# All of x loaded at once, keys of the first eight heads completed early, and one load of keys for each chunk of heads, in a decoder layer on eight cores

## The chip, the cores and the metric

One Trainium2 chip, all 8 NeuronCores of it, no exchange between them. The metric is the time of one launch in device microseconds, that of the slowest core. Each core computes 512 rows of the output.

## What is computed

x has the shape 2 x 2048 x 512 (batch, rows, width), and the attention has 16 heads of 32. From the reference:

```python
x = x + attn(layernorm(x), W_q, W_k, W_v, W_o)
x = x + xattn(layernorm(x), ctx, ctx)
x = x + ffn(layernorm(x), weights, scale, bias)


def xattn(x, w1, w2):
    return gelu(x @ w1.T) @ w2
def attn(x, W_q, W_k, W_v, W_o):
    Q = apply_rope(proj(W_q)); K = apply_rope(proj(W_k)); V = proj(W_v)
    attn = softmax(Q @ K.T / sqrt(32))
    return (attn @ V) @ W_o.T
def ffn(x, weights, scale, bias):
    w = 2.0 * (weights >= 0) - 1
    return clip((x @ w.T) * scale + bias, -100, 100)
```

## The kernel before

A core has the 512 queries of its quarter and all 2048 rows of its batch for keys and values; its own rows come first. Products of float32 values are made as three float16 products (high x high, low x high, high x low: `SPLITS`), where a high part is a rounded copy that ScalarE writes and a low part the difference that VectorE writes. The work has two blocks: `project`, then `attend`. Every engine has its instructions in an order written out by hand, in both.

**The projection** (`project`, line 316). x comes in `NBLK` = 4 blocks of 512 rows. For a block: load (`load_x`, line 390, into one of two halves of `xin`), statistics on VectorE (`statistics`, line 443), inverse root on POOL (line 698), `shifts` (line 463) on VectorE, `normalise` (line 608) on ScalarE, transposes on PE into PSUM (`turn`, line 544, "T"), then high and low parts `xT` (`high`, `low`). `JOBS` (line 109) lists ten jobs (m, n, a): m = 1 keys or 0 queries, block n, a = 0 for heads 0 to 7 or 1 for heads 8 to 15. The queries need block 0 alone. A job is two halves of 12 matmuls on PE (`job`, line 563). ScalarE copies each half to `raw` (`evacuate`), VectorE multiplies by the cosine table of the block (`times_cos`, line 473), POOL by the sine table and adds (`rotate`, line 702), then ScalarE and VectorE make the high and low part of the pair (`high_pair`, `low_pair`) and SyncE stores them to `q_scr` or `k_scr` in DRAM (`store`, line 394). Tables `tab` have two buffers, by n % 2, and the ones of blocks 2 and 3 wait until the earlier ones are used (`load_tables`, line 382). After the jobs PE computes 16 V tiles of 12 matmuls (`values`, line 575, "V"), which ScalarE copies out (`keep`). The V weights' high part is made by ScalarE (`high_weights(2)`), their low part by VectorE (`low_weights(2, c)`, four calls in a row).

**Queries and keys** come back from DRAM in a stacked layout (`Stacks`, line 226): `qs` holds all queries, and a key buffer `ks[i]` holds one chunk of 4 heads over all 2048 rows: rows 0 to 31 high, 32 to 63 high, 64 to 95 low, row 96 ones. A load of keys is six DMAs of 256 KB (`load_keys`, line 249).

**Attention** (`attend`, line 961). The work is cut into 8 units u = (f, c): half f of the queries (256), chunk c of 4 heads, in the order of `unit` (line 118): (0,0), (0,1), (0,2), (0,3), (1,0), ... A unit has 16 steps, one for each 128 keys, 128 steps in all. A step on PE: two pairs of score products (`scores`, L1025), between them whatever `STEP_USES` has for the step, and the value products of the step before last (`values`, L1047; for some steps row sums, L1034). ScalarE takes the exponentials (L1131), POOL adds up the probabilities of 11 of 16 steps (L1259). The exponent needs each row's maximum, which is computed ahead in a second pass over the scores: a unit has 16 pairs of maxima products (`Maxima.blocks`, L281), each reduced by VectorE (`reduce`, L297), and a "turn" that puts the result into a row of `qs`. `schedule` (line 132) deals these out, one pair to a step, and the first `EARLY_TAKES` = 24 pairs behind each third of V tile 7 onward (`FIRST_MAXIMA` = 7), one for three V matmuls. So unit u's maxima run over a unit before its scores, the last at step 103. Units of keys have three buffers, `ks[u % 3]`; chunks 0 and 1 are loaded in the projection, unit 2's keys at the start of attention, and unit u's for u >= 3 when the scores of unit u - 3 are done (line 1001), 8 steps before its first maxima.

The second half of the layer (output projection "wo", context, feed forward; class `Tail`) runs for the first half of the queries at the steps of `TAIL_AT` (line 100), for the second half after step 127.

## Time and profile before

| | us |
|---|---|
| median of 3 runs | 438.13 (437.89 to 448.14) |
| the profiled execution | 435.46 |
| its span, slowest core (0) | 433.6 |
| spans of the other cores | 423.8 to 428.2 |
| start of the first step of attention, core 0 | 153.38 |

The profile is of core 0, in one execution. All later times of the trace are us from its span's start. PE is TensorE's matmuls, DVE VectorE, ACT ScalarE, POOL GpSimd, SPq the DMA issues of SyncE. A row of a timeline gives start, length, engine, line, operation, tiles with their sizes, and a count where several are merged; in brackets stands how long the engine was idle before it, and what it waited for.

### The profile page before, as it was taken

To read this page: it belongs to the slowest core of one execution; us is meant where nothing else is said; L and a number is where in the kernel's file an instruction comes from. 1 tells how busy PE (TensorE), PEld (TensorE's weight loads), DVE (VectorE), ACT (ScalarE), POOL (GpSimd) and SP (SyncE) were. 2 spreads that over 40 slices of the span, in tenths; PEclk is the share of its full clock that TensorE was granted. 3 is DMA by queue.
4 is the path that set the end of the run, shared out by engine and by line. 5 is a ranking of instruction groups with operands and counts; after the bars stand their busy time and mean duration, and the time that the engine had idled before them with its cause. 6 is when DMAs were issued, how large, how long until landed. Compare 5 with 4: busy or idle time off the path is not lost.

```text
span 433.6 us, 7299 instructions; the slowest of 8 cores (423.8 to 433.6 us)
## 1 busy us (share of the span) xinstructions
PE 385.2 (89%) x2881; PEld 167.8 (39%) x2881; DVE 297.8 (69%) x340; ACT 225.3 (52%) x385; POOL 284.0 (65%) x142
## 2 busy tenths in 40 slices
PE   0899949999599986999999989999999999887973
PEld 0445515444143442444444434434444345333341
DVE  3887666661299464677878869778689753688565
ACT  1565553513014165766766756667546668753130
POOL 1079667979302855999888879888588767845110
PEclk9988968889699998999999999999999989999798
DMA  7942479718985079091370640913700000001001
GB/s 216 318 151 98 121 157 108 221 63 111 122 120 194 0 100 224 0 130 20 53 96 2 90 57 7 127 17 54 93 2 2 0 3 2 2 0 50 0 2 48
DMA packets 18857, 34.44 MB, mean 79 GB/s; under 512 B 2219, under 2 KB 10683, under 8 KB 18184
## 3 DMA queue, kind: packets, MB, share of 16 engines
q1 hardware_dynamic: 18824, 33.98, 42.1%
q8 instruction: 23, 0.38, 0.4%
q14 instruction: 10, 0.08, 0.1%
HBM read 27.64 MB, written 6.29 MB: 78 GB/s over the span
## 4 chain that ended last, share of the span: by engine, by line
PE 35%; DVE 13%; DMA 9%; issue 3%; SPq 2%; POOL 2%; ACT 1%; DVEq 0%
PE ps L1047 9%; PE ps L1025 9%; DMA ks<-k_scr 9%; PE ps L281 8%; DVE rmax L297 3%; PE ps L1034 3%; PE ps L830 2%; SPq L256 2%; DVE aT L1185 2%; DVE rc L1180 1%; PE ps L866 1%; PE ps L1076 1%; DVE psum_d L1171 1%; DVE y L947 1%; POOL psum_p L1259 1%
## 5 line engine op out<-in xcount | busy, mean ns | idle before, releaser
L297 DVE TENSOR_REDUCE rmax<-ps 128x2 f32<-128x1024 f32 x128 | 153.7, 1222 | 66.0 <-PE ps L281 65.9
L1259 POOL TENSOR_TENSOR psum_p<-psum_p,pr 128x1024 f32<-128x1024 f32 x69 | 163.9, 2375 | 40.1 <-ACT pr L1131 35.5
L1131 ACT ACTIVATE pr<-ps 128x512 f32<-128x512 f32 x256 | 148.5, 597 | 73.5 <-PE ps L1025 68.7
L1025 PE MATMUL ps<-qs,ks 97*128 97x256 f16 x512 | 97.9, 278 | 1.2 <-POOL ones L1238 1.2
L281 PE MATMUL ps<-ks,qs 96*128 96x512 f16 x256 | 78.0, 386 | 11.5 <-DMA ks<-k_scr 9.6
L1047 PE MATMUL ps<-pr,v_all 128*32 128x256 f32 x1024 | 82.7, 395 | 0.2 <-ACT od L1109 0.2
L1025 PEld LDWEIGHTS ps<-qs,ks 97*128 97x128 f16 x512 | 39.1, 98 | 81.4 <-issue 30.3
L571 PE MATMUL ps<-xT,wkT 128*128 128x512 f16 x192 | 48.9, 414 | 0.8 <-DVE xT L471 0.7
L585 PE MATMUL ps<-wvT,xT 128*128 128x512 f16 x192 | 48.8, 399 | 0.3 <-DVE prod L482 0.3
L281 PEld LDWEIGHTS ps<-ks,qs 96*128 96x128 f16 x256 | 23.2, 99 | 25.9 <-DMA ks<-k_scr 11.2
L1047 PEld LDWEIGHTS ps<-pr,v_all 128*32 128x32 f32 x1024 | 20.3, 108 | 28.0 <-issue 20.8
L571 PEld LDWEIGHTS ps<-xT,wkT 128*128 128x128 f16 x192 | 19.5, 104 | 26.4 <-issue 11.7
L585 PEld LDWEIGHTS ps<-wvT,xT 128*128 128x128 f16 x192 | 19.4, 102 | 25.5 <-issue 8.6
L550 PE MATMUL ps<-ident,xin 128*128 128x128 f32 x64 | 13.7, 338 | 16.9 <-DVE xin L460 11.2
L708 POOL TENSOR_TENSOR prod<-raw,tab 128x1024 f32<-128x1024 f32 x10 | 23.9, 2386 | 7.1 <-issue 7.0
L635 ACT ACTIVATE v_all<-ps 128x512 f32<-128x512 f32 x16 | 9.3, 592 | 34.7 <-PE ps L585 34.6
L1259 POOL TENSOR_TENSOR psum_p<-pr 128x1024 f32<-128x1024 f32 x8 | 18.9, 2358 | 9.4 <-ACT pr L1131 9.4
L744 POOL TENSOR_SCALAR wfT<-prod 128x2048 f16<-128x2048 f32 x1 | 7.1, 7105 | 25.9 <-DMA prod<-in_wf 25.9
L1034 PE MATMUL ps<-pr,ones 128*32 128x256 f32 x296 | 23.2, 386 | 0.0
L623 ACT ACTIVATE raw<-ps 128x512 f32<-128x512 f32 x20 | 11.6, 589 | 20.6 <-PE ps L571 20.6
L711 POOL TENSOR_TENSOR prod<-prod 128x512 f32<-128x512 f32 x10 | 17.9, 1792 | 6.2 <-DVE prod L482 5.5
L487 DVE TENSOR_TENSOR pair<-prod,pair 128x1024 f16<-128x1024 f32 x10 | 15.6, 1562 | 7.3 <-ACT pair L630 7.3
(87 smaller groups left out, 362.7 us busy)
## 6 DMA issues: line engine op xcount, KB each, us to landing
ks<-k_scr SPq DMA_DIRECT2D x48, 256.0 KB, 10.2
...
xin<-in_x SPq DMA_DIRECT2D x4, 256.0 KB, 4.3
...
tab<-in_cos SPq DMA_DIRECT2D x4, 256.0 KB, 8.5
tab<-in_sin SPq DMA_DIRECT2D x4, 256.0 KB, 8.9
```

Of the source, the lines that this page charges most:

```text
L281: ins = pe.matmul(self.ring.ps[:, self.ring.bank(use) + i, :], self.stacks.qs[0:SR, f, c * HC + h, use.qt * P:(use.qt + 1) * P], self.stac ...
L297: dve.tensor_reduce(self.rmax[:, use.u % 2, use.h:use.h + 2, use.qt, use.kb], self.ring.slot(use), AX_X, ALU.max).then_inc(self.ring.freed, 1)
L487: dve.tensor_tensor(pair[:, p, 1, :, :], prod[:, p, EC:OC + 1, :], pair[:, p, 0, :, :], ALU.subtract).then_inc(plo, 1)
L571: ins = pe.matmul(ps[:, into, :], wT[m][:, r, c, col:col + P], xT[:, k, n, c, :], start=(c == 0 and i == 0), stop=(c == CH - 1 and i == 2))
L585: ins = pe.matmul(ps[:, into, :], xT[:, r, n, c, t * P:(t + 1) * P], wT[2][:, k, c, :], start=(c == 0 and j == 0), stop=(c == CH - 1 and j ...
L708: pool.tensor_tensor(prod[:, p, ES:OS + 1, :], raw[:, p, :, :], sin, ALU.mult).then_inc(sin_ok, 1)
L711: pool.tensor_tensor(prod[:, p, EC, :], prod[:, p, EC, :], prod[:, p, OS, :], ALU.subtract).then_inc(re_ok, 1)
L1025: ins = pe.matmul(ps[:, sc_bank(s, half), i * QH:(i + 1) * QH], ks[u % 3][:, h, k * P:(k + 1) * P], qs[:, f, c * HC + h, :], start=True, s ...
L1034: ins = pe.matmul(ps[h * DK:(h + 1) * DK, bank, col:col + QH], ones[:, :], p[h], start=start, stop=start, skip_group_check=True, tile_posi ...
L1047: ins = pe.matmul(ps[h * DK:(h + 1) * DK, OV, 0:QH], v_all[:, k, d0:d0 + DK], p[h], start=(k == 0), stop=(k == KT - 1), skip_group_check=T ...
L1131: act.activation(pr[:, s % NP, half, :], ps[:, sc_bank(s, half), :], ACT.Exp, scale=SM_SCALE).then_inc(ex, 1)
L1259: pool.tensor_tensor(acc, first, pr[:, s % NP, :, :].rearrange("p a n -> p (a n)"), ALU.add).then_inc(ps_p, 1)
```

## The change

- All four blocks of x are loaded at the start. Blocks 2 and 3 go into the memory of key buffer 1, which is now allocated over 128 partitions (`x_blk`), so no load of x waits for transposes.
- Jobs 6 to 9 are in another order: block 2 and block 3 for heads 0 to 7, then block 2 and block 3 for heads 8 to 15. The keys of chunks 0 and 1 are complete after job 7. All transposes of block 3 stand before the second half of job 6.
- The loads of chunks 0 and 1 stand after the store of job 7, that of chunk 1 waits for all transposes. V tiles 0 and 1 stand between jobs 8 and 9, tiles 2 and 3 after job 9.
- VectorE: statistics of block 2 ahead of a low part, the low pair of job 2 ahead of the statistics of block 3, V weights two and two.
- Maxima begin at V tile 4, and 32 pairs (two units) run among the V tiles.
- Units have a new order, (0,0), (1,0), (0,1), (0,2), (0,3), (1,1), (1,2), (1,3), and key buffers go by the chunk, `ks[c % 3]`. Each chunk is loaded once: chunk 2 at the start of attention, chunk 3 into buffer 0 when the first two units' scores are done.
- POOL writes the row of ones of buffer 0 at the start; the others get it by DMA at the start of attention.
- The first half's output projection stands at steps 94 and 98 (before 86 and 90); the inversion of units 4 and on at steps 8 and 9 of the next unit.

The diff, cut (what is left out are the same renamings at other places):

```diff
@@ constants and order @@
-    return (10, 12) if u < NU - 3 else (8, 9)
+    return (10, 12) if u < NU - 4 else (8, 9)
-FIRST_MAXIMA = 7
-EARLY_TAKES = 24
+FIRST_MAXIMA = 4
+EARLY_TAKES = 32
+LATE_WEIGHTS = 10
-TAIL_AT = {("wo", 0): (86, 90), ...
+TAIL_AT = {("wo", 0): (94, 98), ...
-JOBS = [(1, 0, 0), (1, 0, 1), (0, 0, 0), (0, 0, 1)] + [(1, n, a) for n in range(1, NBLK) for a in range(2)]
+JOBS = [(1, 0, 0), (1, 0, 1), (0, 0, 0), (0, 0, 1), (1, 1, 0), (1, 1, 1), (1, 2, 0), (1, 3, 0), (1, 2, 1), (1, 3, 1)]
+TURN_AT = {1: (4, 5, 6, 7), 2: (8, 9, 10, 11), 3: (12, 12, 13, 13)}
+EARLY_VALUES = {8: (0, 1), 9: (2, 3)}
+UNITS = ((0, 0), (1, 0), (0, 1), (0, 2), (0, 3), (1, 1), (1, 2), (1, 3))
 def unit(u):
-    return u // CH, u % CH
+    return UNITS[u]
+def unit_of(f, c):
+    return UNITS.index((f, c))
@@ Stacks @@
-        self.ks = [sb(f"ks{i}", [MR + 1, HC, S], F16) for i in range(2)]
+        self.ks_memory = [sb(f"ks{i}", [P, HC, S], F16) for i in range(2)]
+        self.ks = [memory[0:MR + 1, :, :] for memory in self.ks_memory]
     def wait_keys(self, pe, u):
-        pe.wait_ge(self.ks_in[u % 3], self.KEY_LOADS * (u // 3 + 1))
+        c = unit(u)[1]
+        pe.wait_ge(self.ks_in[c % 3], self.KEY_LOADS * (c // 3 + 1))
@@ project @@
+        x_late = stacks.ks_memory[1][:, :, :].bitcast(F32)
+        x_blk = [xin[:, 0, :, :], xin[:, 1, :, :]] + [x_late[:, 2 * i:2 * i + 2, :].rearrange("p a (b d) -> p (a b) d", d=D) for i in range(2)]
-        for n in range(NBLK):
-            halves = [("J", q, e) for q in range(NJ) if JOBS[q][1] == n for e in range(2)]
...
-        ORDER += [("V", i, 0) for i in range(KT)]
+        for q in range(NJ):
+            for e in range(2):
+                ORDER += [("T", n, c) for n, at in TURN_AT.items() for c in range(CH) if at[c] == 2 * q + e] + [("J", q, e)]
+            ORDER += [("V", i, 0) for i in EARLY_VALUES.get(q, ())]
+        ORDER += [("V", i, 0) for i in range(4, KT)]
                 def load_x(n):
-                    after(sp, turned, CH * (n - 1))
-                    sp.dma_start(xin[:, n % 2, :, :], x_t[n]).then_inc(x_in[n], 16)
+                    sp.dma_start(x_blk[n], x_t[n]).then_inc(x_in[n], 16)
...
                 load_x(2)
+                load_x(3)
                 load_weights(2)
                 store(0)
                 store(1)
-                load_x(3)
...
-                for q in range(6, NJ):
-                    store(q)
-                    if q >= NJ - 2:
-                        a = JOBS[q][2]
-                        sp.wait_ge(stored[a], STORES * NJ // 2)
-                        if a == 0:
-                            stacks.load_keys(sp, 0)
-                            stacks.load_keys(sp, 1)
+                store(6)
+                store(7)
+                for i in range(2):
+                    sp.wait_ge(stored[i], STORES * 4)
+                stacks.load_keys(sp, 0)
+                sp.wait_ge(turned, CH * NBLK)
+                stacks.load_keys(sp, 1)
+                store(8)
+                store(9)
                 load_late()
+                for i in range(2):
+                    sp.wait_ge(stored[i], STORES * 5)
...
@@ values, on PE @@
                         pe.wait_ge(evac, first_maxima - 1)
+                        pe.wait_ge(cos_ok, NJ)
@@ POOL @@
+                pool.memset(stacks.ks[0][MR:MR + 1, :, :], 1.0).then_inc(stacks.ones_ok, 1)
+                pool.wait_ge(stacks.ones_ok, 1)
                 inverse_root(0)
...
-                pool.wait_ge(ro_ok, NJ)
-                for i, keys in enumerate(stacks.ks):
-                    pool.memset(keys[MR:MR + 1, :, :], 1.0).then_inc(stacks.ones_ok, 1)
-                    pool.wait_ge(stacks.ones_ok, i + 1)
@@ attend, on SyncE @@
-                events += [(KT * (u - 2), "keys", u) for u in range(3, NU)]
+                events += [(KT * 2, "keys", 3)]
...
-                        after(sp, sc, 2 * KT * (u - 2))
+                        if u == 3:
+                            sp.wait_ge(sc, 2 * KT * 2)
                         stacks.load_keys(sp, u)
```

SyncE in the projection, where the loads of keys stand (`ks0`, `ks1` are the key buffers, `tab` the tables, `phi` and `plo` the halves of a rotated pair). Before:
```order
L388 DMA tab<-in_cos 128x512 [waits sin_ok,cos_ok]
L388 DMA tab<-in_sin 128x512
...
L401 DMA k_scr<-pair 128x512 [waits phi]
L401 DMA k_scr<-pair 128x512
L401 DMA k_scr<-pair 128x512 [waits plo]
L401 DMA k_scr<-pair 128x512
L256 DMA ks0<-k_scr 16x4x2048 [waits stored0]
L256 DMA ks0<-k_scr 16x4x2048 x5
L256 DMA ks1<-k_scr 16x4x2048 x6
L401 DMA k_scr<-pair 128x512 [waits phi]
```
The same place now:
```order
L406 DMA tab<-in_cos 128x512 [waits sin_ok,cos_ok]
L406 DMA tab<-in_sin 128x512
...
L418 DMA k_scr<-pair 128x512 [waits phi]
L418 DMA k_scr<-pair 128x512
L418 DMA k_scr<-pair 128x512 [waits plo]
L418 DMA k_scr<-pair 128x512
L271 DMA ks0<-k_scr 16x4x2048 [waits stored1,stored0]
L271 DMA ks0<-k_scr 16x4x2048 x5
L271 DMA ks1<-k_scr 16x4x2048 [waits turned]
L271 DMA ks1<-k_scr 16x4x2048 x5
L418 DMA k_scr<-pair 128x512 [waits phi]
```
The loads of `ks0` and `ks1` have moved ahead of two of the ten pairs' stores, and wait for both store semaphores and for the transposes.

VectorE in the projection, from the first V weights to the last cosine product. Before:
```order
L482 SCALAR_TENSOR_TENSOR prod<-ps,tab 128x1024 [waits plo,evac,phi,tab_in0]
L487 TENSOR_TENSOR pair<-prod,pair 128x1024 [waits phi]
L441 SCALAR_TENSOR_TENSOR wvT<-v_all,wvT 128x512 [waits w_hi] x4
L482 SCALAR_TENSOR_TENSOR prod<-ps,tab 128x1024 [waits plo,evac,phi,tab_in1]
L487 TENSOR_TENSOR pair<-prod,pair 128x1024 [waits phi]
L482 SCALAR_TENSOR_TENSOR prod<-ps,tab 128x1024 [waits plo,evac,phi,tab_in1]
L487 TENSOR_TENSOR pair<-prod,pair 128x1024 [waits phi] x2
```
Now:
```order
L501 SCALAR_TENSOR_TENSOR prod<-ps,tab 128x1024 [waits plo,evac,phi,tab_in0]
L506 TENSOR_TENSOR pair<-prod,pair 128x1024 [waits phi]
L460 SCALAR_TENSOR_TENSOR wvT<-v_all,wvT 128x512 [waits w_hi] x2
L501 SCALAR_TENSOR_TENSOR prod<-ps,tab 128x1024 [waits plo,evac,phi,tab_in1]
L506 TENSOR_TENSOR pair<-prod,pair 128x1024 [waits phi]
L460 SCALAR_TENSOR_TENSOR wvT<-v_all,wvT 128x512 [waits w_hi] x2
L501 SCALAR_TENSOR_TENSOR prod<-ps,tab 128x1024 [waits plo,evac,phi,tab_in0]
L506 TENSOR_TENSOR pair<-prod,pair 128x1024 [waits phi]
L501 SCALAR_TENSOR_TENSOR prod<-ps,tab 128x1024 [waits plo,evac,phi,tab_in1]
```
The V weights' low parts have split in two; the second two now stand behind a cosine product that waits for `tab_in1` (block 3's tables), which before stood behind all four.

TensorE where one unit's maxima end and the next unit's begin, with a key buffer's second filling (`ks0` again). Before, at step 24 of attention:
```order
L1025 MATMUL ps<-qs,ks1 128x256 [waits ex]
L1025 MATMUL ps<-qs,ks1 128x256
L281 MATMUL ps<-ks0,qs 128x512 [waits ring_freed,ks_in0]
L281 MATMUL ps<-ks0,qs 128x512
L1025 MATMUL ps<-qs,ks1 128x256 [waits ex]
L1025 MATMUL ps<-qs,ks1 128x256
L1047 MATMUL ps<-pr,v_all 32x256 [waits ex]
L1047 MATMUL ps<-pr,v_all 32x256 x3
```
Now, at step 32:
```order
L1075 MATMUL ps<-pr,v_all 32x256 [waits ex]
L1075 MATMUL ps<-pr,v_all 32x256 x3
L1053 MATMUL ps<-qs,ks1 128x256 [waits ks_in1,ex,m_in0,ks1_ones]
L1053 MATMUL ps<-qs,ks1 128x256
L297 MATMUL ps<-ks0,qs 128x512 [waits ring_freed,ks_in0]
L297 MATMUL ps<-ks0,qs 128x512
L1053 MATMUL ps<-qs,ks1 128x256 [waits ex]
L1053 MATMUL ps<-qs,ks1 128x256
```
Before, the wait for `ks_in0` stands in the middle of a unit's steps; now it stands right behind the scores of step 32, and nothing but the step's first score products lies between the two.

## Rows read from the trace of the kernel before

**Rows 1.** Stretches by window: length, busy us (instructions) of PE, PEld, DVE, ACT, POOL; PEclk, DMA share, GB/s
```profile
183.50:199.80 16.30, 16.30 (x167) 6.88 (x166) 11.86 (x12) 11.45 (x21) 15.44 (x8) 1.00 0.76 99
61.40:76.60 15.20, 14.97 (x61) 7.21 (x62) 8.82 (x9) 7.82 (x13) 10.49 (x6) 0.78 1.15 107
30.00:35.00 5.00, 5.00 (x23) 2.41 (x22) 4.97 (x12) 2.29 (x4) 4.92 (x4) 0.81 0.17 56
169.40:174.00 4.60, 4.60 (x28) 1.58 (x29) 2.63 (x3) 3.29 (x7) 0.00 (x0) 0.63 0.87 313
```

**Rows 2.** Timeline of PE, 28 to 63 us: start us, us, engine line operation [idle before]
```profile
28.93 3.31 PE L571 MATMUL ps<-xT,wqT 128*128 128x512 f16 x12
...
52.29 2.75 PE L571 MATMUL ps<-xT,wkT 128*128 128x512 f16 x12
60.07 0.45 PE L550 MATMUL ps<-ident,xin 128*128 128x128 f32 x1 [5.02 <-ACT xin L612]
...
62.45 5.28 PE L571 MATMUL ps<-xT,wkT 128*128 128x512 f16 x12
```

**Rows 3.** Timeline of all engines, 49 to 60 us, around x block 3
```profile
49.58 2.47 DVE L450 BATCH_NORM_STATS2 stat<-xin 128x6 f32<-128x512 f32 x4 [3.22 <-DMA xin<-in_x]
...
59.11 2.93 ACT L612 ACTIVATE xin<-xin,shift,rstd 128x512 f32<-128x512 f32 x4 [8.05 <-DVE shift L467]
```

**Rows 4.** Timeline of SyncE, 61 to 99 us
```profile
61.39 7.42 SPq L244 DMA_DIRECT2D qs<-q_scr  x12
...
71.18 1.22 SPq L388 DMA_DIRECT2D tab<-in_cos  x1
...
98.90 5.74 SPq L256 DMA_DIRECT2D ks<-k_scr  x12
```

**Rows 5.** DMA issues of 71 to 72 us: KB each, median us from issue to landing
```profile
tab<-in_cos SPq DMA_DIRECT2D x1, 256.0 KB, 8.5
```

**Rows 6.** Timeline of all engines, 82 to 92 us: V weights, job 8's rotation
```profile
82.51 5.71 DVE L441 SCALAR_TENSOR_TENSOR wvT<-v_all,wvT 128x512 f16<-128x512 f32 x4
...
83.81 2.65 POOL L708 TENSOR_TENSOR prod<-raw,tab 128x1024 f32<-128x1024 f32 x1
...
89.50 2.12 POOL L711 TENSOR_TENSOR prod<-prod 128x512 f32<-128x512 f32 x1 [3.03 <-DVE prod L482]
```

**Rows 7.** Timeline of PE, 89 to 152 us: V tiles and first maxima
```profile
89.50 20.92 PE L585 MATMUL ps<-wvT,xT 128*128 128x512 f16 x87 [0.27 <-DVE prod L482]
114.99 1.04 PE L281 MATMUL ps<-ks,qs 96*128 96x512 f16 x2 [4.57 <-DMA ks<-k_scr]
...
126.82 0.60 PE L281 MATMUL ps<-ks,qs 96*128 96x512 f16 x2
...
127.95 0.61 PE L281 MATMUL ps<-ks,qs 96*128 96x512 f16 x2
...
144.21 7.93 PE L585 MATMUL ps<-wvT,xT 128*128 128x512 f16 x36
```

**Rows 8.** Timeline of PE, 169 to 178 us: first steps of attention
```profile
169.37 0.60 PE L281 MATMUL ps<-ks,qs 96*128 96x512 f16 x2 [3.54 <-DMA ks<-k_scr]
...
175.91 0.39 PE L1025 MATMUL ps<-qs,ks 97*128 97x256 f16 x2
...
177.45 0.39 PE L1025 MATMUL ps<-qs,ks 97*128 97x256 f16 x2
```

**Rows 9.** Timelines of SyncE and of PE, 240 to 257 us: a later load of keys
```profile
240.31 2.66 SPq L256 DMA_DIRECT2D ks<-k_scr  x6
...
256.54 0.60 PE L281 MATMUL ps<-ks,qs 96*128 96x512 f16 x2 [1.02 <-DMA ks<-k_scr]
```

**Rows 10.** Waits of 153 to 434 us: us in total, times, longest us
```profile
PE ps L281 <- DMA ks<-k_scr: 5.0, 3, 3.5
```

**Rows 11.** Timeline of PE, 355 us: steps of attention without maxima
```profile
355.53 0.61 PE L1025 MATMUL ps<-qs,ks 97*128 97x256 f16 x4
...
356.64 0.61 PE L1025 MATMUL ps<-qs,ks 97*128 97x256 f16 x4
```

More of the change, by code:

```diff
@@ L282, in blocks @@
                             self.stacks.qs[0:SR, f, c * HC + h, use.qt * P:(use.qt + 1) * P],
-                            self.stacks.ks[use.u % 3][0:SR, h, use.kb * 512:(use.kb + 1) * 512],
+                            self.stacks.ks[c % 3][0:SR, h, use.kb * 512:(use.kb + 1) * 512],
                             start=True, stop=True)
@@ L353, in project @@
         ORDER = [("T", 0, c) for c in range(CH)]
-        for n in range(NBLK):
-            halves = [("J", q, e) for q in range(NJ) if JOBS[q][1] == n for e in range(2)]
-            ahead = [("T", n + 1, c) for c in range(CH)] if n + 1 < NBLK else []
-            at = {len(halves) - CH + c: [chunk] for c, chunk in enumerate(ahead)}
-            for i, half in enumerate(halves):
-                ORDER += at.get(i, []) + [half]
-        ORDER += [("V", i, 0) for i in range(KT)]
+        for q in range(NJ):
[3 more added lines that the diff above has]
+        ORDER += [("V", i, 0) for i in range(4, KT)]
         products = [k for k in ORDER if k[0] != "T"]
@@ L501, in _ @@
                 times_cos(1)
+                statistics(2)
                 low(1, 0)
-                statistics(2)
                 low_pair(0)
@@ L506, in _ @@
                 times_cos(2)
+                shifts(2)
                 low(1, 2)
-                shifts(2)
                 low_pair(1)
@@ L512, in _ @@
                 low(2, 0)
+                low_pair(2)
                 statistics(3)
-                low_pair(2)
                 low(2, 1)
@@ L522, in _ @@
                 low(3, 0)
+                low(3, 1)
                 low_pair(4)
-                low(3, 1)
+                low(3, 2)
+                low(3, 3)
                 times_cos(6)
-                low(3, 2)
                 low_pair(5)
-                low(3, 3)
+                low_weights(2, 0)
+                low_weights(2, 1)
                 times_cos(7)
                 low_pair(6)
-                for c in range(CH):
-                    low_weights(2, c)
+                low_weights(2, 2)
+                low_weights(2, 3)
                 times_cos(8)
@@ L611, in normalise @@
                     for t in range(TB):
-                        act.activation(xin[:, p, t, :], xin[:, p, t, :], ACT.Identity, bias=shift[:, p, t:t + 1], scale=rstd[:, p, t:t + 1]).then_inc(normed, 1)
+                        act.activation(x_blk[n][:, t, :], x_blk[n][:, t, :], ACT.Identity, bias=shift[:, p, t:t + 1], scale=rstd[:, p, t:t + 1]).then_inc(normed, 1)
                 def high(n, c):
@@ L668, in _ @@
                 high(3, 0)
+                high(3, 1)
                 high_pair(4)
                 evacuate(6, 0)
-                high(3, 1)
+                high(3, 2)
+                high(3, 3)
                 evacuate(6, 1)
-                high(3, 2)
+                high_weights(2)
                 high_pair(5)
                 evacuate(7, 0)
-                high(3, 3)
                 evacuate(7, 1)
                 high_pair(6)
-                high_weights(2)
                 evacuate(8, 0)
@@ L682, in _ @@
                 high_pair(7)
+                keep(0)
+                keep(1)
                 evacuate(9, 0)
@@ L685, in _ @@
                 high_pair(8)
-                keep(0)
+                keep(2)
+                keep(3)
                 high_pair(9)
-                for i in range(1, KT):
+                for i in range(4, KT):
                     keep(i)
-                    if i == FIRST_MAXIMA + 2:
+                    if i == LATE_WEIGHTS:
                         late.high_weights(act, prod)
@@ L974, in attend @@
         aP = sb("aP", [P, 2, CH, NQ], F16, st)
-        ones_ok, ks2_ones, sc, ex, pv, od_ok = (sem(n, st) for n in ("ones_ok", "ks2_ones", "sc", "ex", "pv", "od_ok"))
+        ones_ok, sc, ex, pv, od_ok = (sem(n, st) for n in ("ones_ok", "sc", "ex", "pv", "od_ok"))
+        ks_ones = [sem(f"ks{i}_ones", st) for i in (1, 2)]
         ps_p, ps_d, rc_ok, on_ok, a_hi, a_lo = (sem(n, st) for n in ("ps_p", "ps_d", "rc_ok", "on_ok", "a_hi", "a_lo"))
@@ L1015, in scores @@
                     if half == 0 and s == 0:
-                        pe.wait_ge(stacks.ones_ok, 2)
-                    if half == 0 and s == 2 * KT:
-                        pe.wait_ge(ks2_ones, 16)
+                        pe.wait_ge(stacks.ones_ok, 1)
+                    for i in (1, 2):
+                        if half == 0 and s == KT * unit_of(0, i):
+                            pe.wait_ge(ks_ones[i - 1], 16)
                     if half == 0 and k == 0:
@@ L1024, in scores @@
                         h = 2 * half + i
-                        ins = pe.matmul(ps[:, sc_bank(s, half), i * QH:(i + 1) * QH], ks[u % 3][:, h, k * P:(k + 1) * P],
+                        ins = pe.matmul(ps[:, sc_bank(s, half), i * QH:(i + 1) * QH], ks[c % 3][:, h, k * P:(k + 1) * P],
                                         qs[:, f, c * HC + h, :], start=True, stop=True)
```

20 lines of the change are left out of this document (10 added, 10 removed).

## The prediction

> **What bounds the kernel now.** I read the windows first, then the timelines stretch by stretch, then the waits. In a unit of attention PE is busy for the whole of its stretch at granted clock 1.00, with POOL next at 15.44 of 16.30 us [rows 1]: what PE loses there, the kernel loses. In the projection PE has two holes. The first is 5.02 us before the transposes of x block 3 [rows 2]: VectorE had to wait 3.22 us for that block, the shift came late and ScalarE normalised only at 59.11 [rows 3]. The 12 matmuls behind the hole took 5.28 us instead of 2.75 [rows 2]. The second is 4.57 us before the first maxima at 114.99, for keys whose loads were issued from 98.90 on [rows 4, 7]. A third, 3.54 us, stands at step 8 of attention, for the third chunk's keys [rows 8].
>
> **The projection up to the first maxima.** x block 3 is now there early, and VectorE's low pair stands ahead of its statistics. They can start some 2 us before 49.58, and the shift no longer has a low pair and its wait in one line behind a late start; I put the normalising at 54.5 to 55.5 instead of 59.11 (an estimate: the statistics' 2 us, and 2 for the pair that now goes ahead), so 4 us earlier, and the next job half starts near 58.5 instead of 62.45. If the clock stays up, another 2.5 us of the slow 12 matmuls go. Job 7 (which is now block 3, heads 0 to 7) would then end near 70, where before the same four halves ended at 77.
>
> But job 7 now needs block 3's tables, which only job 8 needed before, and their load still stands behind the 12 query loads. Those ran from 61.39, the DMA engines were full until 76.6 at 107 GB/s [rows 1, 4], and the table issued at 71.18 landed 8.5 us later [rows 5], at 79.7. The query loads wait for job 3's stores; these should come 4 us earlier with the pair that goes ahead, so they start at 57.4, the tables are issued at about 67.3 and land at 67.3 + 8.5 = 75.8. Until then POOL can't begin job 7's rotation and VectorE can't take its cosine product, and behind that product VectorE holds a low pair and the second half of the V weights (2 x 5.71 / 4 = 2.9 [rows 6]). Product and pair are as large as what the reduction does in 1.13 [rows 7], so V tile 0 can start at 75.8 + 2.3 + 2.9 = 81, and PE, done with job 8 near 75, gets a new hole of some 6 us.
> The keys' chain from 75.8: before, from the first operation of job 8's rotation at 83.81 over the pair's high and low part and their stores to the issue of the key loads at 98.90 it took 15.1 us, of which 3.03 were a wait for the cosine product [rows 4, 6], so 12.1. The loads are issued at 87.9. From first issue to release took 114.99 - 98.90 = 16.1 us [rows 4, 7], with the other chunk's loads queued behind as now. First maxima at 87.9 + 16.1 = 104.0, instead of 114.99: **-11.0**. PE has V tiles 0 to 3 and job 9 to do from 81 on, 72 matmuls of 0.22 to 0.26, and is ready at 97 to 100: it waits again. Bounds of this term: if the tables hold nothing, the loads start near 83 and the maxima at 99 (-16); if the tables land at 79.7 as before, at 107.5 (-7.5).
>
> **From the first maxima to attention.** The V tiles that stand dense after the maxima are now four (48 matmuls) instead of three (36, 7.93 us [rows 7]): +2.6. Eight more pairs of maxima stand among the V tiles, and with them 24 V matmuls that ran ahead of the maxima before; a slot of one pair and three V matmuls takes 127.95 - 126.82 = 1.13 us, VectorE's reduction being the slower part [rows 7]: +9.0. Sum **+11.6**. Attention so begins where it did, within a few us. The key memset that left POOL's end and the one at its start (POOL idle there until the first statistics) cost nothing; the cover of the one at the start is the 8 us or so in which x block 0 lands.
>
> **Attention.** (a) Unit 2's maxima take chunk 1, which is there; the third chunk is needed at step 16, over 20 us after its issue. The hole at step 8 goes: 3.54 us idle, and 1.6 of slow clock (169.37 to 175.91 is 6.54 us for three steps less their first product; three steps of 1.54 [rows 8], less 0.23, with 0.43 of row sums and 0.11 of a turn are 4.9; the granted clock of 169.4 to 174 was 0.63 [rows 1]): **-5.1**.
> (b) Chunk 3 goes into buffer 0, in which chunk 0 is used by units 0 and 1. SyncE waits for 64 score halves, the end of step 31. Unit 4's maxima, the first of chunk 3, stand in step 32. A load of six DMAs took 256.54 - 240.31 = 16.2 us from first issue to PE's release [rows 9]. Before, such a load had 8 steps to hide in, and 1.02 us stuck out [rows 9]; now PE has only a value product and one pair of scores left, 0.8 us. A wait of **15.4**, then slow clock as after the other holes: 1.6 (step 8) to 4.3 (the first hole: 2.5 for the 12 matmuls and some 1.8 for the transposes ahead); I take 1.6, the hole in attention being the nearest. Behind that wait on PE stand all later scores, value products and maxima; ScalarE, VectorE and POOL run dry, and PE can't use the slack that they gain. **+17.0**, bounds 16.5 and 19.7.
> (c) The other key waits of this stage, 5.0 - 3.54 = 1.5 us [rows 10], go with their loads: **-1.5**.
> (d) The last maxima are out at step 95 instead of 103. A step without them takes PE 1.11 us [rows 11] instead of 1.54: 8 x 0.43 = 3.4 saved if PE alone sets it, nothing if POOL does, which is close behind [rows 1]. **-2.5**. The output product of the first half now stands 3 steps behind its low part instead of 8; I count nothing, up to +1.
> (e) Of 36 key-load DMAs in this stage 24 go; nothing else of DMA is waited for here.
>
> **The sum.** -11.0 + 11.6 - 5.1 + 17.0 - 1.5 - 2.5 = +8.5 us on the profiled execution's 435.46 (span 433.6 and 1.9 around it): 444.0. That execution lies 2.7 under the median of the runs shown, 438.13; on their scale it is 446.6. A measurement here tells some 2% from no change, so 429.4 and 446.9 are the marks: the forecast is slower by 1.9%, just inside.
>
> **The rivals.**
> A, the tables hold nothing: they land before 71, the first maxima come at 99. For it: in the 4 us before the queries the DMA engines are now free of x block 3. Against it: the tables are queued behind the queries whatever came before [rows 4]. 5 us less: 441.6.
> B, the key wait of step 32 is largely hidden or short, and the projection keeps its gain: six DMAs alone on idle queues land in 9 us rather than 16 and the first maxima come at 97. For it: six loads with nothing else took as long as six with twelve queued, so the rate may be the memory's. That is also against it: no load of six in the trace was under 15 us. 8.5 - 7 - 7 = -5.5: 433, not slower than before. It decides from a load of 8 us or less.
> C, slower by over 2%: the tables land as late as before, at 79.7, since SyncE reaches them only when the cosine and sine products of job 5 are done, and the DMA rate, not the issue time, sets the landing. Every later link (cosine product, V weights, rotation, keys) moves by 4 us, and each us of landing past 76 is a us of the kernel: +4, 450.6. For it: the queries' 15 us of full DMA engines [rows 1]. Against it: those start 4 us sooner as well.
> D, slower clock where the work is denser. With PE full the granted clock fell to 0.81 [rows 1], and 12 matmuls took 3.31 instead of 2.75 us [rows 2], 0.047 each. If the 48 dense V matmuls at the stage's end run so, where 36 ran at full clock before, that adds 48 x 0.047 = 2.3: 448.9. Against it: before them VectorE now paces PE for 36 us.
> The Trainium skill, "TensorE: Matmul & The Clock Gate", Part 1, states this as a current limit that takes a whole die to 13/16 of its clock while three or more of its cores run dense matmuls. The 0.81 of the trace agrees with that figure; by the rule, closing the projection's holes brings the limit on sooner, and rival D is what it would cost here.
>
> **How the numbers follow.** The forecast 0.45 (443 to 450 by the bounds of its terms; 0.2 of its 0.45 lie over the upper mark), A 0.19, B 0.06, C 0.2, D 0.1. Slower by over 2%: 0.2 + C's 0.2 + half of D = 0.45. Faster by over 2% would need 429 or less, some 4 us beyond B: 0.03. Within 2%: 0.52. The range from 439 to 452 leaves out B and the far ends of C.
>
> **What would show it.** In the profile after: PE's wait for keys in its first maxima product of step 32, 14 to 16 us long, and a granted clock near one half behind it; this is the step of which I am surest. No key wait before it in attention. The first maxima at 101 to 107, with a PE wait for keys ahead of them; a PE hole of 4 to 7 us before V tile 0, released by VectorE, with the cosine product of job 7 released by the tables. The hole before x block 3 under 2 us. Attention's start within 4 us of 153.4. The prediction is wrong if the load in step 32 lands in under 10 us, if V tile 0 doesn't wait, or if the time is under 439 or over 452.

## Result and profile after

The changed kernel took 460.92 us (median of 4 runs, 459.11 to 463.98), the kernel before in the same comparison 442.66 (437.89 to 448.14); the ratio is 1.053, with an interval from 1.046 to 1.061. The forecast, 446.6 with a range to 452, was too low by 14 us. The numbers can only be understood with this: in some executions the granted clock of a pair of cores stays at 0.81 for well over 100 us, and in this comparison most cores of the changed kernel had that; where stages are compared below, they are medians over the cores whose mean granted clock was above 0.93.

The profiled execution took 460.09 us, its slowest core was 4 (span 458.2). Timeline of PE on it (start, length, engine, line, tiles, count, in brackets idle time and releaser):

```profile
85.01 8.79 PE L607 MATMUL ps<-wvT,xT 128*128 128x512 f16 x24 [6.09 <-DVE wvT L460]
93.62 6.47 PE L592 MATMUL ps<-xT,wkT 128*128 128x512 f16 x24
99.92 7.26 PE L607 MATMUL ps<-wvT,xT 128*128 128x512 f16 x27
107.05 0.70 PE L297 MATMUL ps<-ks,qs 96*128 96x512 f16 x2
107.58 0.96 PE L607 MATMUL ps<-wvT,xT 128*128 128x512 f16 x3
108.36 0.70 PE L297 MATMUL ps<-ks,qs 96*128 96x512 f16 x2
...
149.74 12.78 PE L607 MATMUL ps<-wvT,xT 128*128 128x512 f16 x48
163.71 0.42 PE L1053 MATMUL ps<-qs,ks 97*128 97x256 f16 x2 [1.20 <-POOL ones L1266]
...
223.72 0.39 PE L1053 MATMUL ps<-qs,ks 97*128 97x256 f16 x2
238.30 1.04 PE L297 MATMUL ps<-ks,qs 96*128 96x512 f16 x2 [14.20 <-DMA ks<-k_scr]
239.13 0.63 PE L1053 MATMUL ps<-qs,ks 97*128 97x256 f16 x2
```

Against [rows 7], which is core 0, the first maxima stand at 107.05 instead of 114.99, and PE does not wait for keys ahead of them. A slot of one pair and three V products takes 108.36 - 107.05 = 1.31 us, where it took 1.13. Step 32 has the forecast wait, 14.20 us. SyncE's issues of the same core, and three windows (columns as in [rows 1]):

```profile
67.49 1.57 SPq L406 DMA_DIRECT2D tab<-in_cos  x1
69.11 0.50 SPq L406 DMA_DIRECT2D tab<-in_sin  x1
...
90.61 5.74 SPq L271 DMA_DIRECT2D ks<-k_scr  x12
...
223.25 2.69 SPq L271 DMA_DIRECT2D ks<-k_scr  x6
```

```profile
25.00:60.00 35.00, 34.58 (x152) 17.41 (x150) 25.27 (x37) 20.74 (x34) 27.95 (x18) 0.81 0.54 148
120.00:150.00 30.00, 29.76 (x115) 11.97 (x112) 27.58 (x26) 7.27 (x8) 8.51 (x2) 0.81 0.29 91
...
230.00:240.00 10.00, 1.70 (x8) 0.64 (x12) 0.55 (x1) 0.20 (x1) 0.00 (x0) 0.50 0.68 78
```

The hole of [rows 2] before x block 3 is gone on this core (2.43 us are left on core 0 in `after_again`, below), but PE works at 0.81 in both of the first windows. In the wait of step 32 the clock falls to 0.50; around the shorter hole at step 8 it had been 0.63 [rows 1].

The same kernel ran once more beside others (`after_again`), with all eight cores of the profiled execution above 0.93. Its core 0, timeline of PE, then of ScalarE, then of SyncE, and two windows:

```profile
107.24 1.03 PE L297 MATMUL ps<-ks,qs 96*128 96x512 f16 x2 [3.74 <-DMA ks<-k_scr]
...
109.35 1.06 PE L297 MATMUL ps<-ks,qs 96*128 96x512 f16 x2
...
111.48 1.06 PE L297 MATMUL ps<-ks,qs 96*128 96x512 f16 x2
...
113.36 0.60 PE L297 MATMUL ps<-ks,qs 96*128 96x512 f16 x2
...
146.15 10.53 PE L607 MATMUL ps<-wvT,xT 128*128 128x512 f16 x48
157.96 0.38 PE L1053 MATMUL ps<-qs,ks 97*128 97x256 f16 x2 [1.29 <-POOL ones L1266]
...
160.16 0.27 PE L307 MATMUL ps<-ident,m 128*8 128x128 f32 x1 [0.52 <-DVE rmax L313]
...
161.30 0.60 PE L297 MATMUL ps<-ks,qs 96*128 96x512 f16 x2 [0.42 <-DVE rmax L313]
...
178.44 0.61 PE L1053 MATMUL ps<-qs,ks 97*128 97x256 f16 x2 [3.29 <-ACT pr L1159]
...
233.86 1.03 PE L297 MATMUL ps<-ks,qs 96*128 96x512 f16 x2 [14.39 <-DMA ks<-k_scr]
```

```profile
175.91 0.46 ACT L794 ACTIVATE ctxT<-ctxT_raw 128x308 f16<-128x308 f32 x1 [3.01 <-DMA fbi<-in_fbias]
```

```profile
68.28 1.29 SPq L406 DMA_DIRECT2D tab<-in_cos  x1
69.62 0.50 SPq L406 DMA_DIRECT2D tab<-in_sin  x1
...
90.71 6.81 SPq L271 DMA_DIRECT2D ks<-k_scr  x12
...
158.84 2.93 SPq L271 DMA_DIRECT2D ks<-k_scr  x6
...
163.40 0.43 SPq L789 DMA_DIRECT2D fbi<-in_fbias  x1
```

```profile
120.00:150.00 30.00, 29.07 (x132) 11.26 (x130) 27.55 (x27) 7.89 (x9) 11.18 (x2) 1.00 0.29 91
...
175.00:180.00 5.00, 1.71 (x15) 0.70 (x18) 1.23 (x1) 3.89 (x8) 1.06 (x1) 0.79 0.60 218
```

Here is the wait that the prediction did not have: ScalarE stands 3.01 us for the bias, whose load is issued behind the third chunk's six key loads, and PE stands 3.29 us behind ScalarE, in step 10; the old hole was in step 8. ScalarE's wait for the bias was in the kernel before too (its core 0), behind PE's wait for keys and 0.44 us long:

```profile
171.27 0.46 ACT L771 ACTIVATE ctxT<-ctxT_raw 128x308 f16<-128x308 f32 x1 [0.44 <-DMA fbi<-in_fbias]
```

Stage lengths of all kernels, in us. Stages end where PE starts a step's first score product (the score products, four a step, were counted in the timeline); each start is the median over the cores above 0.93 of the profiled execution, and lengths are differences of these. The last column is the median span of all such cores in all runs, with their number.

| kernel | to first maxima | to attention | steps 0-16 | 16-32 | 32-48 | 48-96 | 96-104 | 104-end | cores | spans of all runs |
|---|---|---|---|---|---|---|---|---|---|---|
| before | 112.2 | 38.2 | 30.7 | 28.5 | 28.4 | 91.0 | 16.7 | 81.9 | 8 | 427.2 (170) |
| after_again | 106.4 | 50.3 | 33.2 | 28.3 | 44.5 | 89.5 | 13.7 | 82.2 | 8 | 447.7 (28) |
| fourth | 104.7 | 49.9 | 35.8 | 29.7 | 28.3 | 89.6 | 15.0 | 82.8 | 6 | 436.3 (20) |
| x_once | 109.5 | 38.6 | 30.9 | 28.4 | 28.3 | 90.4 | 16.2 | 80.6 | 8 | 424.5 (24) |
| tab | 108.4 | 49.9 | 32.4 | 28.3 | 43.9 | 89.6 | 14.2 | 82.0 | 4 | 450.0 (16) |
| t24 | 105.5 | 47.1 | 33.7 | 28.3 | 28.3 | 87.6 | 18.8 | 81.6 | 4 | 430.9 (24) |
| jobs | 110.9 | 36.4 | 31.2 | 28.7 | 28.5 | 90.8 | 16.9 | 82.1 | 8 | 425.1 (32) |
| keys1 | 111.3 | 38.8 | 31.7 | 28.3 | 28.4 | 87.6 | 18.8 | 84.0 | 6 | 428.5 (16) |
| fm7 | 109.9 | 40.1 | 32.7 | 28.3 | 44.9 | 89.6 | 13.5 | 81.9 | 8 | 441.6 (38) |
| fourth_ctx | 106.6 | 49.5 | 36.2 | 30.1 | 28.0 | 89.8 | 14.8 | 81.9 | 8 | 436.4 (30) |
| keys1_ctx | 109.8 | 38.8 | 25.7 | 29.1 | 28.3 | 87.5 | 19.1 | 82.3 | 2 | 422.5 (28) |
| after_ctx | 107.1 | 50.1 | 28.1 | 29.1 | 45.2 | 89.5 | 13.5 | 82.0 | 6 | 443.7 (42) |
| best | 110.0 | 36.4 | 26.8 | 28.7 | 28.3 | 87.5 | 19.4 | 83.2 | 8 | 419.5 (47) |

On like cores, then, the changed kernel is 447.7 - 427.2 = 20.5 us longer, 4.8%: the lower clock is not what made it slower.

### The profile page after: what moved, and what is told of

It reads as the page before. It is cut to its first block, busy times and chain, and to the rows that moved or that the text cites. A ratio compares the mean times of both kernels' runs of the same rounds, so it can differ in the third digit from the quotient of the medians.

```text
span 458.2 us, 7275 instructions; the slowest of 8 cores (447.7 to 458.2 us)
## 1 busy us (share of the span) xinstructions
PE 403.6 (88%) x2881; PEld 174.0 (38%) x2881; DVE 301.0 (66%) x340; ACT 225.7 (49%) x385; POOL 276.6 (60%) x141
## 4 chain that ended last, share of the span: by engine, by line
PE 35%; DVE 13%; DMA 6%; issue 4%; POOL 3%; ACT 2%; SPq 2%; DVEq 0%; ACTq 0%; POOLq 0%
PE ps L1075 10%; PE ps L1053 9%; PE ps L297 7%; PE ps L1062 4%; DVE rmax L313 3%; DMA fbi<-in_fbias 3%; DMA ks<-k_scr 3%; POOL psum_p L1287 2%; DVE aT L1213 2%; PE ps L853 2%; PE ps L889 2%; DVE rc L1208 2%; DVE psum_d L1199 1%; DVE y L970 1%; SPq L271 1%
## 5 line engine op out<-in xcount | busy, mean ns | idle before, releaser
L313 DVE TENSOR_REDUCE rmax<-ps 128x2 f32<-128x1024 f32 x128 | 155.3, 1223 | 69.8 <-PE ps L297 67.6
L1053 PE MATMUL ps<-qs,ks 97*128 97x256 f16 x512 | 99.4, 283 | 2.2 <-POOL ones L1266 1.2
L297 PE MATMUL ps<-ks,qs 96*128 96x512 f16 x256 | 82.1, 404 | 16.9 <-DMA ks<-k_scr 14.2
L1075 PE MATMUL ps<-pr,v_all 128*32 128x256 f32 x1024 | 84.9, 405 | 0.2 <-ACT od L1137 0.2
L607 PE MATMUL ps<-wvT,xT 128*128 128x512 f16 x192 | 58.6, 451 | 6.1 <-DVE wvT L460 6.1
L592 PE MATMUL ps<-xT,wkT 128*128 128x512 f16 x192 | 51.2, 430 | 0.7 <-DVE xT L490 0.7
L297 PEld LDWEIGHTS ps<-ks,qs 96*128 96x128 f16 x256 | 25.0, 102 | 32.9 <-DMA ks<-k_scr 14.9
L1287 POOL TENSOR_TENSOR psum_p<-pr 128x1024 f32<-128x1024 f32 x8 | 18.8, 2355 | 28.7 <-ACT pr L1159 28.7
L607 PEld LDWEIGHTS ps<-wvT,xT 128*128 128x128 f16 x192 | 21.4, 112 | 37.3 <-issue 30.6
L1075 PEld LDWEIGHTS ps<-pr,v_all 128*32 128x32 f32 x1024 | 20.6, 109 | 28.9 <-issue 22.1
L592 PEld LDWEIGHTS ps<-xT,wkT 128*128 128x128 f16 x192 | 20.5, 107 | 28.0 <-issue 23.1
L501 DVE SCALAR_TENSOR_TENSOR prod<-ps,tab 128x1024 f32<-128x1024 f32 x10 | 12.2, 1221 | 23.4 <-ACT raw L645 19.4
L506 DVE TENSOR_TENSOR pair<-prod,pair 128x1024 f16<-128x1024 f32 x10 | 17.7, 1771 | 5.4 <-ACT pair L652 5.4
```

The lines of the kernel that those rows point to most:

```text
L297: ins = pe.matmul(self.ring.ps[:, self.ring.bank(use) + i, :], self.stacks.qs[0:SR, f, c * HC + h, use.qt * P:(use.qt + 1) * P], self.stac ...
L313: dve.tensor_reduce(self.rmax[:, use.u % 2, use.h:use.h + 2, use.qt, use.kb], self.ring.slot(use), AX_X, ALU.max).then_inc(self.ring.freed, 1)
L506: dve.tensor_tensor(pair[:, p, 1, :, :], prod[:, p, EC:OC + 1, :], pair[:, p, 0, :, :], ALU.subtract).then_inc(plo, 1)
L592: ins = pe.matmul(ps[:, into, :], wT[m][:, r, c, col:col + P], xT[:, k, n, c, :], start=(c == 0 and i == 0), stop=(c == CH - 1 and i == 2))
L607: ins = pe.matmul(ps[:, into, :], xT[:, r, n, c, t * P:(t + 1) * P], wT[2][:, k, c, :], start=(c == 0 and j == 0), stop=(c == CH - 1 and j ...
L1053: ins = pe.matmul(ps[:, sc_bank(s, half), i * QH:(i + 1) * QH], ks[c % 3][:, h, k * P:(k + 1) * P], qs[:, f, c * HC + h, :], start=True, s ...
```

## Experiments

**x_once: the kernel before, with x loaded at once.**

```diff
-                    after(sp, turned, CH * (n - 1))
-                    sp.dma_start(xin[:, n % 2, :, :], x_t[n])
+                    sp.dma_start(x_blk[n], x_t[n])
```

> The kernel before with only one part of the change: all blocks of x are loaded at once. Theory 1 (what failed in the forecast is the clock: where the projection's holes are closed the granted clock stays at 0.81 and the matmuls take 3.3 us for 12 instead of 2.75): the 5.02 us hole before block 3 goes, the granted clock of 40 to 80 us falls from about 0.9 to 0.81 on most cores, the time moves by less than 3 us from the kernel before. Rival (the hole was simply lost time): first maxima and end 4 to 8 us earlier, 430 to 434.

Measured: 424.5 on cores above 0.93, against 427.2. The clock did not fall: core 0 was granted 1.00, 0.95 and 0.97 in 25 to 40, 40 to 60 and 60 to 80 us. Its PE timeline:

```profile
56.22 0.30 PE L552 MATMUL ps<-ident,ks 128*128 128x128 f32 x1 [2.00 <-ACT ks L614]
...
108.50 1.04 PE L282 MATMUL ps<-ks,qs 96*128 96x512 f16 x2 [6.42 <-DMA ks<-k_scr]
```

The clock step of theory 1 did not come about; the rival holds in kind, with half its size. The hole shrank from 5.02 [rows 2] to 2.00 us, and PE, earlier now, waits longer for the keys, 6.42 against 4.57 [rows 7].

**fourth: unit 4 reads chunk 3 from a memory of its own** (16 KB in each partition, which four tensors of the tail use from step 94 on).

```diff
+def buffer_of(u):
+    return 3 if u == 4 else unit(u)[1] % 3
-                events += [(KT * 2, "keys", 3)]
+                events += [(1, "keys", 4), (KT * 2, "keys", 3)]
```

> Unit 4 alone reads the fourth chunk's keys from a memory of its own (that of four tail tensors), loaded at the start of attention; nothing else changes. Theory 1 (the wait at step 32 is 14 to 15.5 us of pure loss, and PE had no slack to use it): the wait goes, the slow clock behind it too, 15 to 18 us less than the changed kernel, some 444. Rival (behind that wait the other engines or the ring are late as well, so that much of it stays as another wait): less than 8 us come back, 453 or more.

Measured: median 454.17 of 6 runs (lowest 446.78), 436.3 on cores above 0.93. Steps 32 to 48 are back at 28.3 us, some 16 less; so the wait was pure loss. But steps 0 to 32 took 65.5 instead of 61.5: six more loads now stand ahead of the row of unit 1, and PE waited for that row at step 16, 1.75 us on core 0; what made the rest of the 4.0 us was not followed up. Theory 1 holds for the wait; 447.7 - 436.3 = 11.4 us came back, not 15 to 18.

**t24: 24 pairs of maxima among the V tiles.**

```diff
-EARLY_TAKES = 32
+EARLY_TAKES = 24
```

> The changed kernel with 24 instead of 32 pairs of maxima among the V tiles, so that each unit's maxima come 8 steps later, as before the change. Theory 1 (the key load of six DMAs needs some 16 us, of which 8 steps hide 14): the wait at the fourth chunk's first maxima, now in step 40, is 1 to 3 us instead of 14 to 15.4; 12 to 15 us less than the changed kernel, some 447, and attention starts 5 to 8 us earlier with 8 slots fewer, while the last maxima end at step 103. Rival (the eight slots ahead of attention were free, beside the V matmuls): attention starts no earlier, the gain is 8 to 11.

Measured: median 449.13, 430.9 on cores above 0.93, 17 us under the changed kernel, more than the 12 to 15 expected. In step 40 PE does not wait for keys at all, where 1 to 3 us were expected: on core 2 the load was issued at 213.03 and step 40 began at 227.84, so 14.8 us were enough. Attention starts 4.1 us earlier (152.6 against 156.7), a little less than theory 1 had it.

**tab: the tables of block 3 ahead of the queries.**

```diff
+                store(4)
+                load_tables(3)
+                store(5)
                 for i in range(2):
                     sp.wait_ge(stored[i], STORES * 2)
                 stacks.load_queries(sp)
-                store(4)
-                load_tables(3)
-                store(5)
```

> The changed kernel with the tables of x block 3 (and two stores) ahead of the twelve query loads. Theory 1 (tables behind the queries hold job 7, and with it V tile 0 and the keys): the hole before V tile 0 (4.3 to 7.3 us) shrinks under 1.5 us, the key loads are issued some 5 us earlier, first maxima some 4 us earlier, end 3 to 6 us earlier, some 456. Rival (what holes are closed is paid back by the clock, or the queries' later load delays the key loads): the hole goes, the end moves by less than 2 us.

Measured: 468.04 us (ratio 1.084, 1.079 to 1.089, most cores near 0.90), 450.0 on cores above 0.93, 2.3 more than the changed kernel. Core 4, SyncE, VectorE and PE:

```profile
65.22 0.45 SPq L406 DMA_DIRECT2D tab<-in_sin  x1
...
73.76 6.42 SPq L260 DMA_DIRECT2D qs<-q_scr  x12
...
94.53 5.73 SPq L271 DMA_DIRECT2D ks<-k_scr  x12
```

```profile
72.76 4.52 DVE L460 SCALAR_TENSOR_TENSOR wvT<-v_all,wvT 128x512 f16<-128x512 f32 x2
...
79.47 3.41 DVE L460 SCALAR_TENSOR_TENSOR wvT<-v_all,wvT 128x512 f16<-128x512 f32 x2
```

```profile
82.94 3.60 PE L607 MATMUL ps<-wvT,xT 128*128 128x512 f16 x8 [5.30 <-DVE wvT L460]
...
109.19 1.03 PE L297 MATMUL ps<-ks,qs 96*128 96x512 f16 x2 [7.98 <-DMA ks<-k_scr]
```

Nothing waits for the tables here, and yet V tile 0 starts only 1.2 us earlier (83.2 against 84.4, medians over the cores above 0.93): VectorE's own queue holds it, its V weights taking 4.52 + 3.41 us. The queries now stand ahead of the last stores before the key loads, which are issued at 94.53. Both theories missed: the hole stayed, and the end came 2.3 us later.

**jobs: the new projection with attention as before**, and **fm7: the changed kernel with the first maxima at tile 7.** Both have `FIRST_MAXIMA = 7`; jobs has besides `EARLY_TAKES = 24`, `ks[u % 3]` and the old order of units.

> The changed kernel's projection (x at once, the order of jobs and V tiles, V weights in parts, early key loads) with attention as before: 24 pairs of maxima among the V tiles from tile 7 on, the units in the old order, keys loaded for each unit. Theory 2 (the projection's new order brings forward what PE doesn't wait for long, and its gain is only what the first maxima's wait for keys was, 3 to 5 us; the loss of the changed kernel comes from attention and from the eight more pairs): first maxima at 108 to 112 on cores whose clock stays full, end 0 to 5 us before the kernel before, and a projection clocked at 0.81 no more often than there. Rival (the new projection itself draws the stretch of 0.81 that lasts from 25 or 80 us to about 175 or 220 us in the changed kernel): mean clock near 0.90 on a die or more in most runs, and 12 to 18 us more on those cores.

> The changed kernel with the first maxima among V tile 7 on instead of 4, still 32 pairs. Theory 2 (from V tile 4 on VectorE's 1.13 us per pair and, at a clock of 0.81, PE's 1.31 us set the time, so 36 V products moved ahead of the maxima fill the wait for keys and shorten what follows): first maxima 5 to 8 us later, attention 2 to 4 us earlier on cores at full clock, no earlier on cores at 0.81. Rival (the early start of the maxima is worth what it cost to build): attention starts 4 us or more later than in the changed kernel.

Measured: jobs 430.01 us, ratio 0.985 (0.973 to 0.997), no core of 32 near 0.90, first maxima at 110.9: theory 2. Its 425.1 on cores above 0.93 is no better than the 424.5 of x_once, so the new order of jobs and key loads brought nothing that the earlier loads of x had not. fm7 447.95, ratio 1.024 (1.013 to 1.035), first maxima 3.5 us later (5 to 8 expected) and attention 6.7 us earlier (2 to 4 expected) than in the changed kernel: theory 2 in direction. The two split the time between first maxima and attention: from jobs to fm7, eight pairs more, +3.7 us; from fm7 to the changed kernel, start at tile 4, +10.2.

**keys1: the kernel before with the new units and one load per chunk; keys1_ctx: the same with the context loaded first.**

```diff
-                events = [(-1, "keys", 2), (0, "late", 0),
+                events = [(-1, "keys", 2), (-2, "late", 0),
```

> The kernel before with the attention part of the change alone, except its number of early pairs: the units' order, each chunk's keys loaded once, the first half's output product at steps 94 and 98. Theory 2 (a load of six DMAs needs 16 us from SyncE's wait to PE's release, 8 steps hide 14 of it; the hole at step 8 goes, but ScalarE then waits 1 to 5 us for the context's loads at step 8): key wait of 1 to 3 us in step 40, none in step 8, steps 8 to 16 no shorter than 15 us; the end 0 to 4 us before the kernel before. Rival (the order of the units itself costs, by the tail or the ring): 3 us or more after it.

> keys1 (the kernel before with the new order of units and each chunk's keys loaded once) with the five loads of the context and the bias ahead of the third chunk's six key loads instead of behind them. Theory 3 (the 3.3 us hole at step 8 is PE waiting for ScalarE, ScalarE for the bias behind the keys; the third chunk isn't needed until step 24): the hole goes, steps 8 to 16 take 14.3 to 15 instead of 19.3 us, 4 to 5 us less than keys1 on cores at full clock (some 424 instead of 428.5). Rival (a next wait stands right behind it, as the row of maxima did when the conversion was moved to step 24): steps 8 to 24 as long as in keys1.

Measured: keys1 median 454.94 of 4 runs, half of its cores below 0.93, and 428.5 on the others; keys1_ctx 439.43, and 422.5. ScalarE in keys1 (core 0), then in keys1_ctx (core 4):

```profile
166.97 0.46 ACT L778 ACTIVATE ctxT<-ctxT_raw 128x308 f16<-128x308 f32 x1 [3.38 <-DMA fbi<-in_fbias]
```

```profile
162.13 0.45 ACT L778 ACTIVATE ctxT<-ctxT_raw 128x308 f16<-128x308 f32 x1
```

In keys1 steps 0 to 16 take 31.7 us, 1.0 more than before although no product of them waits for keys; in keys1_ctx 25.7, 5.0 less than before (two cores). Theory 2 was right on what took the hole's place, not on the end, which came 1.3 us after the kernel before and not 0 to 4 ahead of it, nor on step 40: it waits for keys in neither. Theory 3 holds: 6.0 us less than keys1.

**after_ctx: the same edit in the changed kernel; fourth_ctx: fourth with the conversion moved to step 24 instead.**

> The changed kernel with one edit: the five loads of the context and the bias ahead of the third chunk's key loads. Theory 3 (what took the place of the hole at step 8 is ScalarE's wait for the bias, 1 to 5 us, and steps 8 to 16 took 19.6 to 21.4 us on cores at full clock where 14.7 are work): steps 8 to 16 take under 16 us, spans of 442 to 445 on cores at full clock instead of 447.7. Rival (the third chunk's keys, needed at step 16 here and not at 24, or the row of unit 1, then come late by as much as was gained): steps 8 to 24 as long as before, spans of 447 or more.

> As fourth, with the conversion of the context (ScalarE at step 8, POOL at step 10) moved to steps 24 and 26. Theory 2 (with no wait for keys in step 8 any more PE, ScalarE and POOL reach the context's loads early and wait 2.3 to 5.1 us for them): that wait goes, steps 8 to 16 take 14.3 to 15 us, 3 to 5 us less than fourth on cores at full clock. Rival (ScalarE's wait is slack): the same as fourth within 1 us.

Measured: after_ctx 453.56 us, ratio 1.015 (0.999 to 1.031), 443.7 on cores above 0.93, steps 0 to 16 in 28.1 instead of 33.2: theory 3. fourth_ctx 443.51 us, and 436.4: no gain. PE on its core 0:

```profile
191.84 0.61 PE L1058 MATMUL ps<-qs,ks 97*128 97x256 f16 x2 [9.48 <-DMA qs<-mrow]
```

The rival holds by its number, for another reason: behind ScalarE's wait stood the row of unit 1, queued behind twelve key loads and five others. Moving the consumer exposed it. Moving the loads did not in after_ctx, but there six key loads fewer stand ahead of the row as well, so the two runs don't differ in that alone.

**after_again: the changed kernel, beside keys1_ctx and best.**

> The changed kernel itself once more, beside the others on one chip. Theory 3 (on cores at full clock it takes 21 us more than the kernel before: 16 in step 32, about 11 from first maxima to attention, 5 to 7 given back by earlier first maxima, 4 by the last 48 steps; the stretch at 0.81 adds 5 to 10 on the cores that it meets): spans of 447 to 450 on cores with a mean clock over 0.93 and 450 to 460 on those near 0.90. Rival (the whole excess is the clock's): cores over 0.93 at 435 or less.

Measured: 455.66 us, ratio 1.029 (1.021 to 1.037) to a kernel before whose runs all had cores near 0.91 (442.66). 28 of 32 cores were above 0.93, with a median of 447.7: theory 3.

**best: jobs, new units, chunk 3 in its own memory loaded at step 16, context first.**

```diff
+                events = [(-1, "keys", 2), (-2, "late", 0), ...]
+                events += [(KT, "keys", 4), (KT * 2, "keys", 3)]
```

> The changed kernel's projection with the first maxima at V tile 7 and 24 pairs there (as jobs), the new order of units, each chunk's keys loaded once and the fourth chunk in a memory of its own loaded at step 16, the context ahead of the third chunk's keys. Theory 3: no hole over 1 us in attention before step 104; spans of 419 to 422 on cores at full clock, 5 us under jobs, 3% under the kernel before. Rival (one transfer or another is always late at the start of attention): 424 or more, as jobs.

Measured: median 437.72 of 7 runs (lowest 427.43) beside 442.66 of the kernel before (lowest 440.39). On cores above 0.93 the span is 419.5 against 427.2, 1.8% less. That is the span that theory 3 gave, but not its 3%, nor its absence of holes: one wait, for the row of unit 1, is left on five of the eight cores of the profiled execution, longest on core 7:

```profile
177.30 0.61 PE L1058 MATMUL ps<-qs,ks 97*128 97x256 f16 x2 [5.21 <-DMA qs<-mrow]
```

## Why the prediction was wrong

By its terms, with the medians of before and after_again: the sum said +8.5, the cores show 448.2 - 427.6 = +20.6 (differences of unrounded lengths). Two steps failed: the first maxima, read from one core, and hole (a), behind which another wait stood.

- **First maxima, -11.0: -5.8.** On core 0, the one that was read, the number came out in the first profile: 104.53, against 104.0 forecast. That was luck in part. At 0.81 PE reached its first maxima there without a wait (row below), and in after_again core 0 has 107.24. The miss of 5.2 us has two halves. Core 0 was the slowest before, and its first maxima stood 2.8 us behind the median of the eight: the term was read from the outlier. After, the median is 106.4 and not 104.0, the other 2.4 us. Here the tables came later than forecast. The working took 67.3 + 8.5 = 75.8 us, for the cosine table alone; on core 0 of after_again that table was issued at 68.28, the sine table 1.3 us behind it, and POOL could start on the sine table only at 78.34 (row in the last section; the median of the cores is 77.5). From there to the first key load the chain took 90.71 - 78.34 = 12.4 us, as forecast (12.1), and from the first key load to the release 16.5 (16.1 forecast). The hole before V tile 0 was as forecast, 6.09 us (some 6), but its cause only half right: tab shows that VectorE's V weights hold V tile 0 almost as long without the wait for the tables.

```profile
104.53 0.70 PE L297 MATMUL ps<-ks,qs 96*128 96x512 f16 x2
```

- **First maxima to attention, +11.6: +12.1.** This term was right. Its 9.0 for eight slots and 2.6 for twelve more dense products count the same work as the two runs above, which only divide it otherwise. Eight pairs more cost 3.7 us (jobs to fm7), since each also takes three V products with it: 8 x 1.13 less 24 x 0.22 is 3.8. The start at tile 4 costs 10.2 (fm7 to the changed kernel): all 36 products of tiles 4 to 6 move behind it, 36 x 0.22 = 7.9. In their place PE waits for keys ahead of the first maxima (3.74 us above), and slow clock follows that wait (0.50 granted from 107.2 to 112 us): the first three slots took 2.11, 2.13 and 1.88 us, where 1.13 is usual, which accounts for the rest. (The kernel before had such a wait and two such slots too, so they drop out of the +12.1.) So the earlier start loses 6.7 us by attention's start, as fm7 shows.
- **(a) The hole at step 8, -5.1: +2.5 in steps 0 to 16.** This is the step that failed most, 7.6 us. The prediction did not ask what stood behind the hole. ScalarE's wait for the bias was there before as well, hidden by PE's wait for keys; keys1 put it in the hole's place, keys1_ctx removed it, and steps 0 to 16 came out 5.0 shorter than before (two cores). The same edit in the changed kernel took 5.1 us off its 33.2. Of the +2.5, 1.2 stand in steps 0 to 8 (13.3 us against 12.1), where unit 1's last maxima are turned now and PE waits 0.52 and 0.42 us for VectorE; t24, with 24 early pairs, has 12.1 there.
- **(b) Step 32, +17.0: +16.1** (14.39 us of wait on core 0, the rest slow clock). fourth gave all of it back.
- **(c), (d) -4.0: -4.3** in all other steps: -0.3 in 16 to 32, -1.4 in 48 to 96, -3.0 in 96 to 104, +0.4 behind.

The misses are 5.2 + 0.5 + 7.6 - 0.9 - 0.3 = 12.1, and 8.5 + 12.1 = 20.6. The slowest cores of the two first profiles are 458.2 - 433.6 = 24.6 us apart; no run separates the 4.0 us over 20.6 from the difference between cores, but the lower clock of the first profile after is the likely part. Over all eight cores of the first profile after, first maxima to attention took 55.7 us, not 50.4. That is rival D at more than its price: the 48 dense products alone cost 12.78 - 10.53 = 2.25 us, as it said, but the 32 slots took 1.31 us each too. By the current limit that the Trainium skill states ("TensorE: Matmul & The Clock Gate", Part 1), dense matmuls on three or more cores of a die bring 13/16 to the whole die. The traces agree with the figure, 0.81, but not with the whole die. In the first profile, 120 to 150 us, core 0 had 0.81 and core 2 of the same die 1.00, with PE busy for 29.07 of the 30 us; after_again ran the same stage on all eight cores at 1.00. Cores 0 and 2 of the first profile:

```profile
120.00:150.00 30.00, 29.76 (x114) 12.07 (x113) 26.61 (x25) 7.26 (x8) 11.01 (x2) 0.81 0.18 50
120.00:150.00 30.00, 29.07 (x132) 11.25 (x131) 27.45 (x27) 7.89 (x9) 11.17 (x2) 1.00 0.31 93
```

x_once and jobs speak against my first theory, that closed holes bring 0.81: in jobs, with the whole new projection, none of 32 cores had it. Whether the changed kernel draws it oftener stays open: 30 of 32 cores had it in the first comparison, 4 of 32 in the second, and the kernel before 86 of 256.

Rival A fell (no core of the two profiles had its first maxima before 104), B fell (13.5 to 15.5 us of wait in the two profiles). C came about in part: its tables land at 79.7, the forecast's at 75.8, and POOL got them at 78.34, with the keys that much later. tab does not test that link, since it moved the queries as well.
